# Products by turns, the residual added by accumulating transfers, and eleven words of head 1 made early and kept in DRAM

## What was changed

- The 18 products of a tile in heads 1 to 7 are issued in another order: within a bank, first the three row blocks with the first part, then the three with the second, then the three with the third. Before, the three products of one row block followed each other.
- Eleven words of head 1 are made by VectorE among the late projections, one after each of eleven steps. They go into two buffers, are stored in DRAM, and are loaded into their slots of the ring when these come free. The scores of head 1 are spread in late step 9 instead of 23. In head 1 GpSimd has 13 words instead of 16, VectorE 24 instead of 32.
- The residual x + b: before, VectorE added the bias to x in six instructions, stored most of it and loaded it again, and GpSimd added each head to it. Now x is copied from DRAM to DRAM, the bias is added there by an accumulating transfer that GpSimd issues, GpSimd writes each scaled head straight into `res`, and two accumulating transfers add the residual to heads 0 to 3 (in head 4) and 4 to 6 (in head 7). The last head's columns are loaded beforehand and added as before.
- Several small tensors now share memory with others to make room.

```diff
-SIXTEEN = (2, 5, 8, 11, 14, 16, 19, 22, 25, 28, 31, 33, 36, 39, 42, 45)
 SEVENTEEN = (2, 4, 7, 10, 13, 16, 18, 21, 24, 27, 30, 32, 35, 38, 41, 44, 46)
...
-POOL_TILES = (TEN, SIXTEEN) + (SEVENTEEN,) * (HEADS - 2)
-DVE_TILES = tuple(tuple(k for k in range(TILES) if k not in tiles) for tiles in POOL_TILES)
+KEPT_AT = (14, 17, 19, 20, 21, 24, 25, 26, 27, 28, 30)
+KEPT = (17, 20, 14, 23, 26, 29, 32, 35, 38, 41, 44)
+KEPT_SLOTS = 2
+LOADED_BEFORE_WORDS = 3
+FIRST_OF_POOL = (2, 5, 8, 11, 15, 19, 22, 27, 31, 36, 40, 43, 46)
+
+POOL_TILES = (TEN, FIRST_OF_POOL) + (SEVENTEEN,) * (HEADS - 2)
+DVE_TILES = tuple(tuple(k for k in range(TILES) if k not in tiles and (h != 1 or k not in KEPT)) for h, tiles in enumerate(POOL_TILES))
 PROJECTS_AT = (0, 1) + tuple(range(5, 46, 3))
 EARLY = len(PROJECTS_AT)
...
-SPREAD_FIRST_AT = 23
+SPREAD_FIRST_AT = 9
...
-OWN_AFTER = (28,30,47,47,47,47)
-BIASED_AT = (20, 21, 27, 28, 30, 31)
-OWN_SLOTS = 2
+BIASED_AT = 26
+RESIDUAL_OF = {4: (0, 4), HEADS - 1: (4, HEADS - 1)}
+RESIDUAL_AFTER = 3
...
+def kept_after(k):
+
+    return masks_by(KEPT_AT[k]) + RAW - 1
...
-    bias_row = sums[:, :, :].rearrange("p t c -> p (t c)")[:, 0:F_OUT]
     warm = y[:, 0, :, :].rearrange("p h d -> p (h d)").bitcast(bf16)[:, 0:4 * P]
+    s_arg, s_expo, s_lead = (y[:, 2, :, :].rearrange("p h d -> p (h d)")[:, k * RT * HEADS:(k + 1) * RT * HEADS] for k in range(3))
...
+    free = sums[:, :, :].rearrange("p t c -> p (t c)")
+    small = free[:, F_IN + KB * SC:F_IN + KB * SC + FB * SC + FB]
...
-    wa_t = sums[:, :, :].rearrange("p t c -> p (t c)")[0:SC, 0:F_IN]
+    wa_t = free[0:SC, 0:F_IN]
+    wa_parts = free[:, F_IN:F_IN + KB * SC].bitcast(f16).rearrange("p (k w s) -> p k w s", k=KB, w=2)
+    s_rows = free[0:RT * HEADS, 0:P]
+    kept = (free[:, 0:ROWS], res[:, RT - 2:RT, :].rearrange("p t f -> p (t f)")[:, 0:ROWS])
...
+    own_copied, biased, last_loaded, residual_added = sem("own_copied"), sem("biased"), sem("last_loaded"), sem("residual_added")
     counts_set, means_set, act_moments = sem("counts_set"), sem("means_set"), sem("act_moments")
...
+    words_kept = sem("words_kept")
+    kept_stored = [sem(f"kept_stored{k}") for k in range(KEPT_SLOTS)]
+    kept_loaded = [sem(f"kept_loaded{k}") for k in range(len(KEPT))]
...
-            def store_own(k):
-                sp.wait_ge(biased, k + 1)
-                sp.dma_start(t["x_biased"][k * P:(k + 1) * P, :], own_rows(k)).then_inc(own_stored, 16)
-
-            def load_own(k):
-
-                if k >= OWN_SLOTS:
-                    if k % OWN_SLOTS == 0:
-                        for own in range(k - OWN_SLOTS, k):
-                            store_own(own)
-                    sp.wait_ge(own_stored, 16 * (k // OWN_SLOTS * OWN_SLOTS))
-                sp.dma_start(own_rows(k), t["x"][k * P:(k + 1) * P, :]).then_inc(own_loaded[k % OWN_SLOTS], 16)
+            def store_kept(k):
+                sp.wait_ge(words_kept, k + 1)
+                sp.dma_start(t["kept"][k], kept[k % KEPT_SLOTS]).then_inc(kept_stored[k % KEPT_SLOTS], 16)
+
+            def load_kept(k):
+
+                n = TILES + KEPT[k]
+                sp.wait_ge(tiles_done, freed_by(n))
+                sp.wait_ge(kept_stored[k % KEPT_SLOTS], slot_count(k, KEPT_SLOTS))
+                sp.dma_start(word[:, slot_of(n), :], t["kept"][k]).then_inc(kept_loaded[k], 16)
...
-            sp.dma_start(bias_row[:, :], t["b"].broadcast_to([P, F_OUT])).then_inc(bias_loaded, 16)
...
-                for k in range(RT):
-                    if OWN_AFTER[k] == i:
-                        load_own(k)
-
+                for k in range(len(KEPT)):
+                    if kept_after(k) == i:
+                        store_kept(k)
+
+            sp.dma_start(t["x_biased"], t["x"]).then_inc(own_copied, 16)
+            for k in range(len(KEPT)):
+                if kept_after(k) >= TILES:
+                    store_kept(k)
+            for k in sorted(range(len(KEPT)), key=lambda k: KEPT[k]):
+                if k == LOADED_BEFORE_WORDS:
+                    load_words(2)
+                load_kept(k)
             sp.wait_ge(projected, TILES)
-            sp.dma_start(res[:, 0:RT - OWN_SLOTS, :], t["x_biased"].rearrange("(t i) f -> i t f", i=P)).then_inc(res_loaded, 16)
-            for h in range(2, HEADS):
+            sp.wait_ge(biased, 16)
+            for k in range(KEPT_SLOTS):
+                sp.wait_ge(kept_stored[k], slot_count(len(KEPT) - 1 - (len(KEPT) - 1 - k) % KEPT_SLOTS, KEPT_SLOTS))
+            sp.dma_start(res[:, :, LAST:F_OUT], t["x_biased"].rearrange("(t i) f -> i t f", i=P)[:, :, LAST:F_OUT]).then_inc(last_loaded, 16)
+            for h in range(3, HEADS):
                 load_words(h)
...
+                if h == 1 and m in KEPT:
+                    pe.wait_ge(kept_loaded[KEPT.index(m)], 16)
+                elif m in POOL_TILES[h]:
                     pe.wait_ge(pool_words, words_before(POOL_TILES, h, m) + 1)
                 else:
                     pe.wait_ge(dve_words, words_before(DVE_TILES, h, m) + 1)
 
             def multiply_in_one(h, m, b, hi, lo, v):
 
-                for place in range(PER_BANK):
-                    rows = slice((b * PER_BANK + place) * P, (b * PER_BANK + place + 1) * P)
-                    out = acc[h % 2][:, b, place * COL:(place + 1) * COL]
-                    nc.tensor.matmul(out, hi[:, rows], v[:, 0:COL], start=m == 0 and place == 0, stop=False, skip_group_check=True)
-                    nc.tensor.matmul(out, hi[:, rows], v[:, COL:PAIR], start=False, stop=False, skip_group_check=True)
-                    last = nc.tensor.matmul(out, lo[:, rows], v[:, 0:COL], start=False, stop=True, skip_group_check=True)
+                for turn, (part, own) in enumerate(((hi, v[:, 0:COL]), (hi, v[:, COL:PAIR]), (lo, v[:, 0:COL]))):
+                    for place in range(PER_BANK):
+                        first = (b * PER_BANK + place) * P
+                        out = acc[h % 2][:, b, place * COL:(place + 1) * COL]
+                        last = nc.tensor.matmul(out, part[:, first:first + P], own, start=m == 0 and place == 0 and turn == 0,
+                                                stop=turn == 2, skip_group_check=True)
                 return last
...
-                            act.wait_ge(biased, RT)
+                            act.wait_ge(kept_stored[0], slot_count(len(KEPT) - 1 - (len(KEPT) - 1) % KEPT_SLOTS, KEPT_SLOTS))
                         if h >= 2:
-                            act.wait_ge(heads_added, h - 1)
+                            act.wait_ge(heads_out, h - 1)
...
-            act.wait_ge(heads_added, HEADS - 1)
+            act.wait_ge(residual_added, 16 * len(RESIDUAL_OF))
...
+                if m == 2:
+                    dve.wait_ge(words_packed, 1)
...
-            def add_bias(k):
-                dve.wait_ge(own_loaded[k % OWN_SLOTS], slot_count(k, OWN_SLOTS))
-                dve.wait_ge(bias_loaded, 16)
-                nc.vector.tensor_tensor(own_rows(k), own_rows(k), bias_row[:, :], ALU.add).then_inc(biased, 1)
...
+            def keep_word(k):
+                m = KEPT[k]
+                if k == 0:
+                    dve.wait_ge(s_spread, 2)
+                    dve.wait_ge(rows_stored, 16)
+                if k >= KEPT_SLOTS:
+                    dve.wait_ge(kept_stored[k % KEPT_SLOTS], slot_count(k - KEPT_SLOTS, KEPT_SLOTS))
+                wait_mask(dve, PLACE_OF[m])
+                nc.vector.scalar_tensor_tensor(
+                    out=kept[k % KEPT_SLOTS], in0=s_ps[1][:, 0:ROWS], scalar=r_word[:, m, 1:2],
+                    in1=mask[:, m, :], op0=ALU.max, op1=ALU.mult).then_inc(words_kept, 1)
...
-                if j in BIASED_AT:
-                    add_bias(BIASED_AT.index(j))
...
+                if j in KEPT_AT:
+                    keep_word(KEPT_AT.index(j))
...
-            dve.wait_ge(heads_added, HEADS - 1)
+            dve.wait_ge(residual_added, 16 * len(RESIDUAL_OF))
...
+                dve.wait_ge(last_loaded, 16)
...
-            def add_head(h):
+            def place_head(h):
                 pool.wait_ge(invs_set, h + 1)
-                out = sums[:, :, 0:DH]
-                nc.gpsimd.tensor_tensor(out, out, inv[:, :].unsqueeze(2).broadcast_to([P, RT, DH]), ALU.mult).then_inc(heads_out, 1)
-                pool.wait_ge(heads_out, h + 1)
-                pool.wait_ge(res_loaded, 16)
-                if h:
-                    pool.wait_ge(biased, RT)
-                cols = res[:, :, h * DH:(h + 1) * DH]
-                nc.gpsimd.tensor_tensor(cols, cols, out, ALU.add).then_inc(heads_added, 1)
+                nc.gpsimd.tensor_tensor(res[:, :, h * DH:(h + 1) * DH], sums[:, :, 0:DH], inv[:, :].unsqueeze(2).broadcast_to([P, RT, DH]),
+                                        ALU.mult).then_inc(heads_out, 1)
+
+            def add_bias():
+
+                pool.wait_ge(own_copied, 16)
```

(38 more changed lines are left out.)

## The program it belongs to

```python
def gnn(x, adj, W, b, aw):                    # x 6144x512, adj 6144x6144, W 512x512, aw 8x64x2
    h = (x @ W.T + b).reshape(N, H, DH).transpose(1, 0, 2)          # N=6144, H=8, DH=64
    a = jnp.einsum('hnd,hdk->hnk', h, aw)
    scores = jax.nn.leaky_relu(a[:, :, 0][:, :, None] + a[:, :, 1][:, None, :], 0.2)
    mask = (adj > 0)[None, :, :]
    scores = jnp.where(mask, scores, -1e9)
    p = jnp.where(mask, jax.nn.softmax(scores, axis=2), 0.0)
    out = jnp.einsum('hij,hjd->hid', p, h)
    return out.transpose(1, 0, 2).reshape(N, H * DH)

out = layernorm(x + gnn(x, adj, W, b, aw))    # over the 512 features, eps 1e-5
```

## Where the time went without the edit

| | before |
|---|---|
| device time, median of 3 | 388.29 us (388.07 to 390.58) |
| the profiled execution, its own time | 388.46 us |
| its span on the slowest core | 386.7 us |
| spans of the eight cores | 383.7 to 386.7 us |
| granted clock of TensorE, mean | 0.99 |
| busy: TensorE / VectorE / ScalarE / GpSimd | 365.9 / 350.3 / 330.2 / 318.0 us |
| bytes moved by DMA | 42.96 MB |

### One profiled run, no edit

How to read it: one execution, slowest core, us unless ns; L and a number is a source line. 1 busy time by engine, 2 the same in 40 slices (tenths; PEclk the granted TensorE clock), 3 DMA queues, 4 the chain that set the end, 5 groups by cost and what they waited for, 6 DMA issues and landing times.

```text
span 386.7 us, 17010 instructions; the slowest of 8 cores (383.7 to 386.7 us)
## 1 busy us (share of the span) xinstructions
PE 365.9 (95%) x7671; PEld 288.4 (75%) x7671; DVE 350.3 (91%) x477; ACT 330.2 (85%) x459; POOL 318.0 (82%) x259
## 2 busy tenths in 40 slices
PE   8999999989999999997999999999999999999890
PEld 2454555445565656556999999999999999999890
DVE  0889998989978865999899999999999999999995
ACT  1676664398899899878999999999999999999992
POOL 1298794168788975998799999999999999999981
PEclk9999999999999999999999999999999999999997
DMA  6998999689997672025002001001010010000004
GB/s 187 325 264 220 240 276 241 217 238 282 263 295 210 191 197 86 29 81 152 5 5 43 5 7 43 4 20 29 4 34 15 3 41 9 3 3 5 3 3 164
DMA packets 19240, 42.96 MB, mean 111 GB/s; under 512 B 2224, under 2 KB 2272, under 8 KB 19168
## 3 DMA queue, kind: packets, MB, share of 16 engines
q1 hardware_dynamic: 19168, 41.88, 38.2%
HBM read 39.23 MB, written 2.65 MB: 108 GB/s over the span
## 4 chain that ended last, share of the span: by engine, by line
POOL 46%; PE 31%; DVE 11%; DMA 4%; issue 3%; SPq 2%; ACT 2%; DVEq 0%; ACTq 0%; POOLq 0%
POOL word L969 42%; PE acc L440 21%; DMA x_in<-x_t_dram 4%; PE acc L506 3%; DVE word L765 2%; POOL res L1005 2%; PE acc L508 2%; POOL sums L999 1%; DVE x_max L708 1%; PE acc L493 1%; PE acc L492 1%; PE acc L494 1%; DVE place L713 1%; DVE y L743 1%; SPq L326 1%
## 5 line engine op out<-in xcount | busy, mean ns | idle before, releaser
L765 DVE SCALAR_TENSOR_TENSOR word<-s_ps,r_word,mask 128x768 f32<-128x768 f32 x256 | 239.7, 1011 | 0.6 <-PE acc L494 0.6
L969 POOL TENSOR_TENSOR word<-word,mask 128x768 f32<-128x768 f32 x128 | 197.4, 1574 | 16.1 <-ACT word L573 14.8
L492 PE MATMUL acc<-place,word 128*128 128x65 f16 x2016 | 189.1, 193 | 3.6 <-POOL word L969 3.6
L493 PE MATMUL acc<-place,word 128*128 128x65 f16 x2016 | 189.1, 196 | 2.4 <-issue 2.4
L492 PEld LDWEIGHTS acc<-place,word 128*128 128x128 bf16 x2016 | 187.2, 97 | 4.6 <-POOL word L969 4.6
L494 PEld LDWEIGHTS acc<-place,word 128*128 128x128 f16 x2016 | 187.3, 100 | 2.6 <-issue 2.6
L494 PE MATMUL acc<-place,word 128*128 128x65 f16 x2016 | 189.0, 192 | 0.0
L493 PEld LDWEIGHTS acc<-place,word 128*128 128x128 bf16 x2016 | 187.3, 97 | 0.1
L440 PE MATMUL acc<-w_parts,place 128*128 128x512 f16 x576 | 131.9, 379 | 1.4 <-DVE y L743 1.2
L567 ACT ACTIVATE word<-s_sb,neg_r_word 128x768 f32<-128x768 f32 x128 | 123.7, 973 | 2.9 <-PE acc L494 2.4
L573 ACT ACTIVATE word<-word,r_word 128x768 f32<-128x768 f32 x128 | 123.7, 975 | 0.5
(11 more groups left out here) (105 smaller groups left out, 229.7 us busy)
## 6 DMA issues: line engine op xcount, KB each, us to landing
raw<-adj_t_dram SPq DMA_DIRECT2D x48, 384.0 KB, 5.8
x_in<-x_t_dram SPq DMA_DIRECT2D x48, 256.0 KB, 4.9
s_sb<-s_rows_dram SPq DMA_DIRECT2D x7, 384.0 KB, 3.8
res<-x_dram SPq DMA_DIRECT2D x6, 256.0 KB, 3.0
out_dram<-res SPq DMA_DIRECT2D x6, 256.0 KB, 2.7
place<-w_n_dram SPq DMA_DIRECT2D x4, 256.0 KB, 4.8
place<-w_t_dram SPq DMA_DIRECT2D x4, 256.0 KB, 7.0
x_biased_dram<-res SPq DMA_DIRECT2D x4, 256.0 KB, 3.4
```

What stands on the lines that cost most here:

```text
L492: nc.tensor.matmul(out, hi[:, rows], v[:, 0:COL], start=m == 0 and place == 0, stop=False, skip_group_check=True)
L493: nc.tensor.matmul(out, hi[:, rows], v[:, COL:PAIR], start=False, stop=False, skip_group_check=True)
L765: nc.vector.scalar_tensor_tensor(out=word[:, slot_of(n), :], in0=s_ps[h % 2][:, 0:ROWS], scalar=r_word[:, k, h:h + 1], in1=mask[:, k, :], ...
L969: nc.gpsimd.tensor_tensor(tile, tile, mask[:, tile_at(h, m), :], ALU.mult).then_inc(pool_words, 1)
```

## Measured

Slower: a run takes 4.4% more time than it did.

The changed kernel takes 406.1 us (median of 4 runs, 405.12 to 406.74), the kernel before 388.29 us beside it (median of 3, 388.07 to 390.58). The ratio is 1.0436 (95% interval 1.0409 to 1.0463): slower by 4.4%, where 382 us had been forecast.

What follows compares the result with a forecast made beforehand. The prediction took the making of words by VectorE and GpSimd to bound the seven later heads, TensorE some 7% behind. 388.3 us less 7.4 for VectorE's words in head 1, plus about 1 for issuing transfers, gave 382 us, range 376 to 388.

Steps and rivals of the forecast that it cites:

- a gain of 7.4 us of VectorE's work: Head 1: VectorE makes 24 words instead of 32, at 0.93 us each, so 7.4 us less.
- the stores and loads would run when the queues are nearly idle: Stores and loads of the kept words run behind the mask loads, when the queues are nearly idle; no time was added.
- "about 1 us" for the issue: Issuing the transfers, three of them on GpSimd, was put into the sum as plus about 1 us.
- That words bound all seven heads: Seven later heads: VectorE and GpSimd need 0.599 us a tile for words, TensorE 0.556 us, some 7% behind.
- perhaps half of the gain would be held back: Without 1 ns less per start from the new product order, TensorE's 187 us and head changes hold back perhaps half of 7.4 us.
- VectorE's slack in the late projections: Late projections: VectorE drops 7.9 us of bias additions, adds eleven words of about 1.0 us; 3 us more fit its 13.6 us wait.
- The order of the products: Heads 1 to 7: if products by turns bring a start down by 1 ns, TensorE gains 6 us over 6048 products; alone nothing.
- The way to the other side that was named: GpSimd held several us per accumulating transfer, VectorE waiting for the last head's residual: 393 us; slower by over 1% had 0.09.

## Afterwards

### Why the prediction was wrong

The forecast was 382 us, a gain of 7.4 us of VectorE's work, and 406.1 us came.

**The main cause** is one transfer: the bias, broadcast to 768 rows and added to a copy of x in DRAM, held up the transfers behind it. The profile of the changed kernel shows it landing 29.1 us after its issue, with its queue holding 80.5% of the DMA time from 163 to 187 us. With this transfer left out, the kernel took 394.15 us instead of 406.1: 12.0 of the 16.9 us by which it is above the 389.2 us that the kernel before took beside that run. What stood behind it at this place was the store of a kept word, issued 3 us later and landed after 21.6 us. VectorE waited 12.5 us for that store's buffer, with the last scaling of head 0's values behind it in its program; ScalarE, GpSimd and TensorE (13.8 us) waited for that scaling, and the granted clock fell to 0.58 and 0.74 in the 20 us from 180 on. How much of the 12.0 us is the wait and how much the lower clock was not separated.

**The step that failed**: that the stores and loads would run when the queues are nearly idle. The forecast looked at the queues of the kernel before and not at what the change itself puts into them: the copy of x (15.1 us from issue to landing), the bias transfer and eleven stores, all but three of the stores between the last mask loads and head 1; and the eleven loads of the kept words fall into head 1 itself. The DMA share between 157 and 175 us is 0.18 before and 0.65 after. The price of a transfer was taken as "about 1 us" for the issue. That was right for GpSimd, which went on 1.0 us after it, but the transfer's own time on the DMA engines was never put into the sum. From the pages of the profile: the software queue has 7.6% of 403.3 us, 30.7 us of all 16 engines, and 2.6% of 392.1 us, 10.2 us, without this transfer; so 20.5 us for 1.5 MB.

**It isn't only a matter of place.** With the transfer moved to head 2, away from all stores and loads of words, the kernel took 409.3 us. On its slowest core TensorE stood for 13.85 us, and in the 16.5 us from 210 the DMA records hold no fetch of instructions, where the kernel before has four in the same 16.5 us. One other core shows the same; on the remaining six, one fetch came in the middle, and TensorE stood 7.7 to 10.6 us in all, in two pieces. On every core it went on 0.5 to 1.5 us after a fetch had ended. Cut into six pieces over heads 2 and 3, the same bytes gave 397.9 us and no wait over 2.0 us. So in the heads 11.4 of the 15.2 us that the transfer cost came from sending it as one block of some 20 us; at its first place it was not tried in pieces. The Trainium skill, "Runtime: NRT & Kernel Launch", section "Instruction fetch mechanics", says that an engine's instructions are refilled in blocks of 16 KiB (256 instructions) through a DMA queue of its own; the page of the profile agrees, 60 packets with 0.98 MB on the instruction queue. The same section says that this cost is mostly hidden; in the heads of the kernel before it is so, where TensorE's waits for no cause that the profile shows are 2.4 us in all on the slowest core, and it isn't beside a block of 20 us. The Trainium skill, "DMA: Bandwidth & Descriptors", section "Queues, rings and completion order", says that a DMA engine changes between queues only after a whole packet, of up to 64 descriptors. By such a rule a fetch waits until the group of rows that its DMA engine has begun is through, which agrees with gaps of 8 to 12 us on six cores and 18 us on two, some 4 us otherwise. It was not one group for the whole transfer, as a fetch came in the middle on six cores; no run shows how the rows were grouped.

**The plain write.** With the same transfer as a write without accumulation, which also went in 384 packets of 4 KB instead of 768 of 2 KB, the kernel took 401.4 us. So these two together are 4.7 us of the 12.0, and 7.2 us remain for the plain write of 1.5 MB.

**That words bound all seven heads** was right for heads 3 to 5, where the pace is 28.5 us a head in both traces, and wrong for head 1, where the saving was to be made. Without bias transfer and kept words, head 1 took 27.2 us in the median of the cores, near TensorE's own 26.7 us (48 tiles of 0.556 us) and its head changes: there the makers of words run as far ahead as the ring lets them, and TensorE is the bound. Head 1 took 28.9 us in the kernel before, so hardly 2 us could be had there, not 7.4. What VectorE saved it spent waiting for TensorE to free slots, 6.7 us on the slowest core and 3.4 to 5.8 on the others, in the kernel with the kept words and without the bias transfer. The forecast had said that perhaps half of the gain would be held back if the new order of the products gave nothing; it gave nothing, and the sum had taken the whole 7.4 us.

**VectorE's slack in the late projections** was mis-sized by its place. The wait of 13.6 us counted as room for the kept words lies before 157 us; from there to the end of that stage VectorE was busy 18.0 of 18.0 us. Six of the eleven kept words are made in the last eight of the 32 steps. With the kept words, and without the bias transfer, VectorE also waits 4.7 us for stores, and its last scaling came at 177.8 us, against 173.5 us with neither. Head 1 then ran beside their loads with the DMA share at 0.66 to 0.94, and TensorE had short waits that no semaphore explains, 1.0 to 3.1 us in all on each core. In the DMA records each of the 15 of them over 0.4 us ends 1.3 to 1.6 us after an instruction fetch has ended, so they are late fetches too; how much of the loss they make, no run isolates. In all, the kept words cost 4.0 us (394.15 against 390.17 us).

**The order of the products** gave nothing: a product starts 30.7 ns after the one before it against 30.9, and the new order alone, in the kernel before, took 388.87 us against 389.22 us, ratio 0.9994 (0.9972 to 1.0017).

**The way to the other side that was named**, GpSimd held at its transfers and the residual of the last head late, did not happen: GpSimd went on after 1.0 us, and the distance from the sums of head 5 to the end is 62.6 us against 62.4.

**The sum of what the runs showed**: 12.0 for the bias transfer, 4.0 for the kept words, and 0.9 us left for the copy of x, the residual's transfers and all the rest, which is hardly beyond the measurement (ratio 1.0024, 1.0003 to 1.0045).

### What to carry to other kernels

A transfer has two prices, the issue on its engine and the time that it holds the DMA engines; the second goes into the sum of whoever has a transfer behind it, and here TensorE had one too, its own instructions. In the heads it fetched 16 KB every 4 us, and a block of 20 us stopped it in head 2 where nothing else was in the queues. Cut into six pieces there, the same DRAM-to-DRAM transfer cost 11 us less; left out, 15 us less. Work taken out of a stage gains only what binds that stage: read the pace of that very head, and look for slack in the steps where the work will stand, not in the sum over the stage.

### What was unexpected of the hardware

- One DMA transfer can starve TensorE of instructions: 13.85 us of standing, shown as "issue", with no fetch in 16.5 us on the slowest core; 7.7 us or more on every core, each stop over 0.5 to 1.5 us after the end of a fetch.
- Adding 1.5 MB to DRAM from a broadcast row took 20.5 us of all 16 DMA engines (about 77 GB/s); as a plain write 14.2 us (6.1% of 399.5 us less the 10.2 us). In the same runs a load of 384 KB of a kept word landed after 4.5 us.
